# Eight row maxima of an attention job, in eight beats in a row and nearer to the scores

**Trace summary.** How to read it: one execution, slowest core, us unless ns; L and a number is a source line. 1 busy time by engine, 2 the same in 40 slices (tenths; PEclk the granted TensorE clock), 3 DMA queues, 4 the chain that set the end, 5 groups by cost and what they waited for, 6 DMA issues and landing times.

```text
span 169.6 us, 2713 instructions; the slowest of 8 cores (165.1 to 169.6 us)
## 1 busy us (share of the span) xinstructions
PE 148.2 (87%) x956; PEld 82.8 (49%) x956; DVE 104.3 (61%) x296; ACT 78.5 (46%) x174; POOL 30.6 (18%) x35
## 2 busy tenths in 40 slices
PE   6374998796999998999979999899999969999883
PEld 1223575355533434343244463422477749967673
DVE  2059671596596868588785963264436867355860
ACT  3020023230286766666665747778312548315800
POOL 8326429800000075000100000000000300010500
PEclk9999999997599999999999999999999999999999
DMA  5872278403203950403113061000000000000001
GB/s 128 87 231 85 42 145 205 129 1 97 94 0 95 326 165 0 146 0 86 64 27 123 0 188 71 6 4 0 0 0 4 0 0 0 4 0 0 2 4 31
DMA packets 8189, 10.98 MB, mean 65 GB/s; under 512 B 2440, under 2 KB 6912, under 8 KB 8048
## 3 DMA queue, kind: packets, MB, share of 16 engines
q1 hardware_dynamic: 7904, 10.42, 22.5%
q10 hardware_dynamic: 272, 0.39, 0.8%
HBM read 8.56 MB, written 2.18 MB: 63 GB/s over the span
## 4 chain that ended last, share of the span: by engine, by line
PE 66%; DVE 18%; DMA 5%; ACT 4%; issue 3%; POOL 1%; SPq 0%; DVEq 0%; ACTq 0%; POOLq 0%
PE banks L692 13%; PE banks L679 10%; PE banks L663 8%; DVE mx L1077 6%; DMA xs<-x 5%; PE banks L603 5%; PE banks L568 4%; PE banks L613 3%; PE banks L910 3%; PE banks L977 2%; DVE xn L1043 2%; PE banks L848 2%; ACT pt L451 2%; PE banks L888 2%; PE banks L728 1%
## 5 line engine op out<-in xcount | busy, mean ns | idle before, releaser
L1077 DVE TENSOR_REDUCE mx<-banks 128x4 f32<-128x616 f32 x64 | 48.5, 795 | 19.0 <-PE banks L663 18.8
L451 ACT ACTIVATE pt<-banks 128x512 f32<-128x512 f32 x80 | 45.0, 593 | 20.0 <-PE banks L679 19.6
L679 PE MATMUL banks<-asked,keys 128*128 128x512 f16 x80 | 30.6, 390 | 0.8 <-ACT pt L451 0.6
L663 PE MATMUL banks<-keys,asked 128*128 128x308 f16 x128 | 28.3, 306 | 3.1 <-DVE mx L1077 3.1
L692 PE MATMUL banks<-pt,v 128*32 128x512 f32 x192 | 25.6, 605 | 0.0
L663 PEld LDWEIGHTS banks<-keys,asked 128*128 128x128 f16 x128 | 12.0, 104 | 14.5 <-DVE mx L1077 6.7
L568 PE MATMUL banks<-zeros 128*128 128x512 bf16 x44 | 17.1, 509 | 2.1 <-DVE zeros L1051 1.2
L679 PEld LDWEIGHTS banks<-asked,keys 128*128 128x128 f16 x80 | 8.1, 104 | 21.2 <-ACT pt L451 15.6
L385 POOL TENSOR_TENSOR rstd<-ve,consts_f 128x2 f32<-128x2 f32 x3 | 2.1, 709 | 82.9 <-DVE ve L1036 82.9
L603 PEld LDWEIGHTS banks<-wkv,ctx_wide 112*128 112x128 f32 x64 | 10.3, 240 | 1.6 <-issue 1.5
L603 PE MATMUL banks<-wkv,ctx_wide 112*128 112x36 f32 x64 | 10.1, 312 | 0.8 <-ACT v L423 0.8
(11 more groups left out here) (176 smaller groups left out, 206.8 us busy)
## 6 DMA issues: line engine op xcount, KB each, us to landing
w_late_s<-w_late SPq DMA_DIRECT2D x4, 596.0 KB, 4.2
q_parts<-qp SPq DMA_DIRECT2D x12, 128.0 KB, 2.4
asked<-q_parts SPq DMA_DIRECT2D x8, 192.0 KB, 3.4
xr<-xT SPq DMA_DIRECT2D x1, 1024.0 KB, 5.5
xs<-x SPq DMA_DIRECT2D x1, 768.0 KB, 9.6
consts_b<-const_b SPq DMA_DIRECT2D x1, 608.0 KB, 5.1
k_parts<-kp SPq DMA_DIRECT2D x3, 154.0 KB
keys<-k_parts SPq DMA_DIRECT2D x4, 115.5 KB
```

The lines of the kernel that those rows point to most:

```text
L451: a.activation(pt0[:, t % PT, :], ps[SCORES[t % 2]], ACT.Exp, scale=SCALE0).then_inc(s["a_exp"], 1)
L663: last = mm(ps[MAXIMA[t % 2] + r][:, 0:2 * NK], qst[:, b, g, i * P:(i + 1) * P], kst[:, B * g + b, r * 2 * NK:(r + 1) * 2 * NK], start=Tru ...
L679: mm(ps[SCORES[t % 2]], kst[:, B * g + b, j * P:(j + 1) * P], qst[:, b, g, :], start=True, stop=True).then_inc(s["a_s"], 1)
L1077: v.reduce_max(mx[:, k % 2, :, m % 2, m // 2].rearrange("p (r a) -> p r a", r=2), banks[:, at:at + 2, 0:2 * NK].rearrange("p r (a k) -> p ...
```

**Old kernel.**

| what | us |
|---|---|
| median of 3 runs | 172.2 |
| lowest and highest of them | 171.7, 173.86 |
| the profiled execution, its time | 171.49 |
| its span on the slowest core | 169.6 |
| TensorE matmul, busy | 148.2 |
| VectorE, busy | 104.3 |
| ScalarE, busy | 78.5 |

**Task.**

```python
q = (query @ Wq + bq).reshape(B, Nq, NUM_HEADS, HEAD_DIM).transpose(0, 2, 1, 3)
k = (key @ Wk + bk).reshape(B, Nk, NUM_HEADS, HEAD_DIM).transpose(0, 2, 1, 3)
v = (value @ Wv + bv).reshape(B, Nk, NUM_HEADS, HEAD_DIM).transpose(0, 2, 1, 3)
attn = jnp.einsum('bhqd,bhkd->bhqk', q, k) * SCALE
attn = jax.nn.softmax(attn, axis=-1)
out = jnp.einsum('bhqk,bhkd->bhqd', attn, v)
out = out.transpose(0, 2, 1, 3).reshape(B, Nq, QUERY_DIM)
return out @ Wo + bo
```

**Patch.** The table of beats for the eight maxima of a job is another one. The first beat of the whole list is its first entry, so the list begins at beat -15 and no longer at -18. All else keeps its beat.

```diff
-MAX_AT = [-18, -17, -16, -14, -13, -12, -10, -9]
+MAX_AT = [-15, -14, -13, -12, -11, -10, -9, -8]
 MAX_TURN, MAX_OUT = -7, -6
```

**Estimate beforehand.** The prediction took TensorE to bound the eighty beats of attention. Its terms, 4.1 - 1.8 + 1.0 + 0.3 - 0.4, summed to +3.2 us, giving 175.4 us, range 172.2 to 177.8.

**Effect.** The kernel now needs 3.4% more time.

The changed kernel takes 177.62 us (median; 176.46 to 178.41), the kernel before 171.95 us in the same comparison: 5.7 us slower, ratio 1.0335 with an interval of 1.0258 to 1.0412.

What follows compares the result with a forecast made beforehand.

Steps and rivals of the forecast that it cites:

- TensorE stands 0.58 us at each turn: At the transpose needing all eight maxima, between beats 3 and 63: TensorE waits about 0.58 us, seven times, +4.1 us.
- The 0.60 us that TensorE waits for the normalisation: Before turning the attended rows: VectorE is free for the normalisation, so this wait goes in three jobs, -1.8 us.
- In the job with the own rows: At beat 42: the last maximum stands behind the own rows' normalisation, starting near 85.3 in place of 84.3, +1.0 us.
- Ahead of the first score: Before the first score: two pairs fewer, but job 0's last maximum comes behind the low parts' 1.40 us, about -0.4 us.
- The way to the other side: Shorter head and freed normalisation repay the turns, whose stalls only move waits for ScalarE's exponentials: 171.8 us; no separate chance.
- one maximum more: Behind the first score: one more maximum falls there than before, +0.3 us.

**Why the prediction went the right way and was too small.**

It said slower, 175.4 us; measured were 177.62 us, +5.7 in place of +3.2. The larger chance, 0.51, it gave to a change within 2%, and 0.44 to the slowdown of over 2% that came. The main cause of the slowdown is the one it named: eight times, once a job, TensorE stands in front of the turn, the transpose that needs all eight maxima, since the last of them is now issued only one beat earlier. These waits are 6.9 us in the trace, 5.1 of them in the seven turns between the first and the last score, and that stretch grew by 5.2 us, from 73.8 to 79.0, on cores whose granted clock was full throughout it. Three runs show it. With the row of eight moved one beat earlier, still without holes, the waits fell to 1.2 us, the stretch to 75.4 us and the time to 170.33 us, level with the kernel before (ratio 0.9975). With the ready transposes of the attended values put ahead of the turn, nothing else changed, the waits fell to 2.9 us, the stretch to 76.4 us and the time to 173.31, 1.6% above the kernel before. With the holes kept and all maxima one beat nearer, the waits were 4.6 us, and the kernel was 1.7% slower than before. The nearness is not the whole: 1.6 us of the longer stretch stayed when the row of eight without holes was put back at the old distance.

Term by term:

- "TensorE stands 0.58 us at each turn, seven times: +4.1." Right in kind, short in size. The waits are 0.68 us in most turns, 0.76 in the first and 0.90 in the job with the own rows, 5.1 in all. The reduction was taken as half of a row of two, 0.755 us; alone it takes 0.80, and 0.06 us more pass to the turn.
- "The 0.60 us that TensorE waits for the normalisation should go in three jobs: -1.8." This failed. Those waits, 2.2 us before, are 1.1 after, and 0.4 us are new: the transpose of the attended rows also needs the bank of the maxima, and their negation on ScalarE came later with the turn. VectorE was indeed free, but it waited 0.81 us for transposes that stand behind the turn. A late step pushes back all that follows it on TensorE, the very work that was to gain.
- "In the job with the own rows the last maximum comes behind their normalisation: +1.0." Wrong. In the program the maximum of a beat comes ahead of that normalisation; the trace has the reductions from 86.64 and the normalisation at 88.05. The turn waited 0.90 us there, 0.2 more than the others.
- "Ahead of the first score: -0.4." Nothing came. The first turn waits 1.84 us for the last reduction, which stands behind the low halves of the queries on VectorE; from the first maximum to the first score the cores with a granted clock of 0.87 there take 12.8 to 13.4 us before and 13.2 or 13.3 after.
- The way to the other side, that the stalls only move waits which ScalarE's exponentials would cause anyway (171.8 us), did not come: the scores waited 0.6 us for the exponentials before, so there was little to move.
- Not foreseen: in the profiled execution of the changed kernel the slowest core lost 1.7 us behind the last score to a lower granted clock.

The two opposite errors, +1.0 for the own rows and -1.8 for the normalisation, partly cancelled; with the right figures (5.1 for the turns, about -0.7 for the normalisation with the new 0.4, 0.3 for one maximum more) the sum is 4.7 for the stretch, where 5.2 was measured. That the forecast came as near as it did is in part luck. Counted over the whole stretch (one core of each kernel, at full granted clock), TensorE's idle time grew by 4.3 us, from 3.8 to 8.1, and its recorded busy time by 1.1, from 70.0 to 71.1, of which 0.4 are the one maximum more.

The change has two halves, and each was also run alone. In the stretch they cost the same: it is 75.4 us with the row without holes at the old distance, and 75.4 us with the holes kept and the maxima one beat nearer, each 1.6 us over the kernel before. Both together cost 5.2 us, 2.0 more than the sum. The waits at the turn differ by as much: in the seven turns they are 5.1 us in the changed kernel and 3.1 in the nearer table with holes, since there a maximum of the next job, 0.27 us of work, lies between the last reduction and the turn and covers part of it, 0.41 us of wait in place of 0.68. In the row without holes that place is empty. Whether that is all that the two have on each other was not tried. Where the row alone loses its 1.6 us stays open: the turns wait 1.2 us there and the normalisation's waits are less than before, while TensorE's matmuls are recorded as busy 1.3 us longer (71.3 against 70.0; the ends of matmuls are modelled in the records, so some of it may be waiting).

In the time the two halves look less alike, 0.9975 for the row alone and 1.0173 for the nearness alone. The row alone took about 0.9 us less than the kernel before between the first maximum and the first score (12.0 to 12.4 us, from 12.8 to 13.4, at nearly the same granted clock), and the nearer table's profiled execution had six cores at a lower clock behind the last score. How much of the 1.7% is the table's own is not shown.

**What to carry to other kernels.**

In a pipeline written as a table of beats, count the beats between a result's last piece and its consumer against the producer's own latency: here 0.80 us of reduction against one beat with one score of work, on an engine that does its matmuls in order. If the consumer must stand near, put other ready work of the same engine ahead of it; that alone took the stretch from 79.0 to 76.4 us, half of what had been lost there, and the time from 3.35% to 1.56% above the kernel before. And count on a late step to delay also the steps behind it that were to profit.

**What the runs showed of the hardware that was not expected.**

The last 32 matmuls of the kernel, 128 by 128, run at different clocks on different cores of one execution. The changed kernel, core 3, then core 4: TensorE's timeline at the end.

```profile
165.84 0.29 PE L986 MATMUL banks<-consts_b,c 128*48 128x128 bf16 x2 [0.75 <-DVE c L1276]
166.60 1.04 PE L994 MATMUL banks<-cT,consts_b 48*128 48x256 bf16 x8 [0.47 <-ACT cT L559]
167.57 5.46 PE L977 MATMUL banks<-w_late_s,keys 128*128 128x128 f32 x32
```

```profile
162.69 0.29 PE L986 MATMUL banks<-consts_b,c 128*48 128x128 bf16 x2 [0.74 <-DVE c L1276]
163.45 1.04 PE L994 MATMUL banks<-cT,consts_b 48*128 48x256 bf16 x8 [0.47 <-ACT cT L559]
164.42 3.84 PE L977 MATMUL banks<-w_late_s,keys 128*128 128x128 f32 x32
```

The idle times ahead are the same, 0.75 and 0.47 us, and yet the row takes 5.46 us on one core and 3.84 on the other. The granted clock fell from 2.4 to 1.2 GHz for a part of it on core 3, after those waits. The busy times of core 3 from 165 to 170 us by engine (PE, PEld, DVE, ACT, POOL), and behind them the mean granted clock, 0.81 of full speed, show it:

```profile
165.00:170.00 5.00, 3.79 (x24) 3.23 (x24) 3.42 (x13) 0.71 (x3) 0.00 (x0) 0.81 0.01 3
```

The table of beats alone does not decide it. In the one profiled execution of each kernel, four of eight cores had it in the changed kernel, none in the one with the same table and the transposes ahead of the turn, none in the kernel before, three in the one with the row a beat earlier, six in the one with the holes kept and the maxima nearer. Which core it hits is open. Behind the last score the cores that had it took 51.4 to 51.6 us, the others 49.8 or 49.9.
